# Attention values with V as the stationary operand, and the division by the softmax sums moved to GpSimd

**Profile.** How to read it: one execution, slowest core, us unless ns; L and a number is a source line. 1 busy time by engine, 2 the same in 40 slices (tenths; PEclk the granted TensorE clock), 3 DMA queues, 4 the chain that set the end, 5 groups by cost and what they waited for, 6 DMA issues and landing times.

```text
span 644.1 us, 13583 instructions
## 1 busy us (share of the span) xinstructions
PE 579.9 (90%) x4580; PEld 552.6 (86%) x4580; DVE 446.5 (69%) x1777; ACT 348.9 (54%) x991; POOL 287.3 (45%) x404
## 2 busy tenths in 40 slices
PE   1739868899999999999999999999999999997964
PEld 1439757799999999999999999999999999996964
DVE  5594464478777877797679866897778766754852
ACT  2125857666755665566555675567566655531210
POOL 2379887827263545437452836092627300100001
PEclk9999978999999999999999999999999999997976
DMA  6080121000000000000000000000000000000000
GB/s 184 2 294 1 39 76 38 2 1 2 2 2 2 2 10 1 2 2 10 1 3 1 2 11 2 1 2 10 2 1 2 11 2 2 2 9 1 1 9 8
DMA packets 9076, 12.05 MB, mean 19 GB/s; under 512 B 664, under 2 KB 7080, under 8 KB 8880
## 3 DMA queue, kind: packets, MB, share of 16 engines
q1 hardware_dynamic: 9008, 11.19, 5.5%
HBM read 10.11 MB, written 1.07 MB: 17 GB/s over the span
## 4 chain that ended last, share of the span: by engine, by line
PE 61%; DVE 18%; ACT 8%; issue 7%; POOL 5%; DMA 1%; DVEq 0%; POOLq 0%; SPq 0%; ACTq 0%
PE bank_d L505 6%; PE bank_m L431 4%; PE bank_d L530 3%; DVE hid L1179 3%; PE bank_s L390 3%; PE bank_pv L415 3%; PE bank_pv L416 3%; PE bank_s L391 3%; PE bank_pv L414 3%; PE bank_g L362 3%; PE bank_m L377 3%; PE bank_g L364 2%; PE bank_g L363 2%; ACT prob L728 2%; PE bank_u L364 2%
## 5 line engine op out<-in xcount | busy, mean ns | idle before, releaser
L728 ACT ACTIVATE prob<-prob,s_min 128x129 f32<-128x129 f32 (+1 forms) x256 | 114.1, 448 | 69.8 <-DVE s_min L1009 69.8
L270 POOL TENSOR_TENSOR bias_b<-bias_all,mask_row 128x257 f32<-128x257 f32 x120 | 85.1, 709 | 65.1 <-DVE mask_row L1054 65.1
L1009 DVE CUSTOM_DVE_ANT_0 prob<-bank_s,bias_b 128x129 f32<-128x129 f32 (+1 forms) x256 | 81.1, 354 | 16.9 <-issue 16.8
L390 PE MATMUL bank_s<-kT_hi,qT 128*128 128x130 f32 (+1 forms) x256 | 77.4, 327 | 7.0 <-DVE s_min L1009 3.6
L505 PE MATMUL bank_d<-down,hid 128*128 128x128 f32 x576 | 76.8, 276 | 1.2 <-DVE acc L1202 1.0
L737 ACT ACTIVATE probT<-bank_pt 128x384 f32<-128x384 f32 x128 | 62.1, 485 | 25.4 <-PE bank_pt L401 25.4
L887 POOL TENSOR_TENSOR q_raw<-q_raw,rn 128x512 f32<-128x512 f32 x32 | 33.9, 1058 | 93.8 <-DVE rn L992 93.8
L391 PE MATMUL bank_s<-kT_lo,qT 128*128 128x130 f32 (+1 forms) x256 | 73.5, 287 | 0.0
L505 PEld LDWEIGHTS bank_d<-down,hid 128*128 128x128 f32 x576 | 70.0, 192 | 2.5 <-DVE acc L1202 2.5
L1179 DVE SCALAR_TENSOR_TENSOR hid<-act_g,bank_g 128x512 f32<-128x512 f32 x72 | 49.1, 682 | 27.8 <-ACT act_g L747 27.2
L1188 DVE TENSOR_TENSOR hid<-hid,bank_u 128x512 f32<-128x512 f32 x96 | 63.8, 664 | 3.3
(11 more groups left out here) (192 smaller groups left out, 1657.6 us busy)
## 6 DMA issues: line engine op xcount, KB each, us to landing
hid<-in_split SPq DMA_DIRECT2D x9, 295.0 KB, 2.9
bias_all<-bias_by_distance SPq DMA_DIRECT2D x4, 512.0 KB, 5.9
down<-in_down SPq DMA_DIRECT2D x1, 1984.0 KB, 11.3
out<-norm SPq DMA_DIRECT2D x8, 128.0 KB, 1.8
x_sb<-in_x SPq DMA_DIRECT2D x1, 896.0 KB, 8.9
bias_b<-in_split SPq DMA_DIRECT2D x1, 584.0 KB, 5.1
oT<-in_rows SPq DMA_DIRECT2D x1, 384.0 KB, 5.5
oT<-in_rows SPq DMA_DIRECT2D x1, 320.0 KB, 4.3
```

What stands on the lines that cost most here:

```text
L270: engine.tensor_tensor(bias_b[:, h, SB1:SB1 + S + 1], bias_all[:, h, :], mask_row[:, SB1:SB1 + S + 1], ALU.add)
L390: nc.tensor.matmul(dst, q[:, t * P:(t + 1) * P], kT_hi[:, at:at + w], start=True, stop=False)
L728: i = nc.scalar.activation(p[:, at:at + w], p[:, at:at + w], ACT.Exp, scale=-1.0, bias=s_min[:, h % 4, t:t + 1], accum_out=s_sum[:, t, h:h ...
L1009: i = V.tensor_tensor_reduce(out=prob[:, h % 4, at:at + w], in0=bank_s[h % 2][:, at:at + w], in1=bias_b[:, h, at:at + w], scale=1.0, scala ...
```

**Old kernel.**

- time, median of 3 runs: 644.73 us (644.72 to 645.73)
- the profiled execution: time, span: 645.92 us, 644.1 us
- busy TensorE, VectorE, ScalarE, GpSimd: 579.9, 446.5, 348.9, 287.3 us
- chain that ended last: PE 61%, DVE 18%, ACT 8%, issue 7%, POOL 5%
- in 280 to 346 us, about one turn: TensorE, VectorE, ScalarE, GpSimd busy: 65.39, 50.76, 40.91, 33.81 of 66 us
- granted TensorE clock there: 1.00 of full speed

**Computes.**

```python
q = (xn @ Wq).reshape(b, n, HEADS, DIM_HEAD).transpose(0, 2, 1, 3)
kv = xn @ Wkv
k, v = (kv[..., :DIM_HEAD], kv[..., DIM_HEAD:])
...                                  # a null key and value in front; l2norm and scales of q and k
sim = jnp.einsum('bhid,bjd->bhij', q, k) * SCALE
sim = sim + attn_bias                # causal and padding masks follow
attn = jax.nn.softmax(sim, axis=-1)
out = jnp.einsum('bhij,bjd->bhid', attn, v)
out = out.transpose(0, 2, 1, 3).reshape(b, n, HEADS * DIM_HEAD)
return ln(out @ Wout, g_out)
...                                  # then two mixtures of experts, and a layer norm
```

**Modification.** V becomes the stationary operand, once for the lower and once for the upper 64 columns of the array, and the transposed probabilities of two heads stream past, so that `bank_pv` holds the output of a pair of heads already transposed. ScalarE copies it, not yet scaled, to `oT` after each pair. The transposes of the output go. After eight heads VectorE inverts their sums; TensorE transposes these to 16 rows, ScalarE copies them out, one DMA stores them in DRAM and two load them back, each row repeated over 64 partitions, into `r_rep` (the space of `sq`). GpSimd then multiplies half of `oT` by it: the first half in step 11, the second in step 2 of the next turn. The output projection waits for the second.

```diff
+            def spread_sums(i, b):                      # SyncE
+                n = 2 * b + i
+                sp.wait_ge(m_free, m_use(f"RT{i}", b, parts(b)) + 1)
+                wait(sp, r_loaded, 32 * n)
...
+                sp.dma_start(r_dram, rT[:, i, :]).then_inc(r_stored, 16)
+                sp.wait_ge(r_stored, 16 * (n + 1))
+                wait(sp, o_scaled, n)
+                if i == 0 and parts(b)["pre"]:
+                    sp.wait_ge(ss_ready, (b + 2) * QROUNDS)
+                for j in range(2):
+                    src = bass.AP(rel_dram.tensor, j * HALF * REL, [[0, DH], [REL, HALF], [1, P]])
+                    sp.dma_start(r_rep[j * DH:(j + 1) * DH].rearrange("p g (t s) -> p (g t) s", t=T),
+                                 src).then_inc(r_loaded, 16)
...
-            def values(h, b):                           # TensorE
-                n = b * HEADS + h
-                pe.wait_ge(pt_copied, n + 1)
...
-                    wait(pe, on_ready, b * GROUPS + h // 4)
-                pt, o = probT[:, h % 2, :], (h % 4) * DH
-                out0 = bank_pv[:, o:o + DH]
-                out1 = bank_pv[:, 4 * DH + o:4 * DH + o + DH]
-                nc.tensor.matmul(out0, pt[:, 0:P], val[:, 0, :], start=True, stop=True)
-                nc.tensor.matmul(out1, pt[:, P:2 * P], val[:, 0, :], start=True, stop=False)
-                nc.tensor.matmul(out1, pt[:, 2 * P:3 * P], val[:, 1, :], start=False, stop=True).then_inc(pv_done, 1)
-
-            def o_transposes(g, bo, b, has):
...
+            def values(g, b):
+                n = b * PAIRS + g
+                pe.wait_ge(pt_copied, 2 * n + 2)
...
+                wait(pe, o_copied, n)
+                first, second = (probT[:, (2 * g + j) % 4, :] for j in range(2))
+                low, high = bank_pv[0:DH, 0:S], bank_pv[DH:P, 0:S]
+                nc.tensor.matmul(low, val[:, 0, :], first[:, 0:S], start=True, stop=False)
+                nc.tensor.matmul(high, val[:, 0, :], second[:, 0:S], start=True, stop=False)
+                nc.tensor.matmul(low[:, P:S], val[:, 1, :], first[:, S:S + P], start=False, stop=True)
+                nc.tensor.matmul(high[:, P:S], val[:, 1, :], second[:, S:S + P], start=False,
+                                 stop=True).then_inc(pv_done, 1)
+
+            def sums_transpose(i, b, has):
+                take_m(f"RT{i}", b, has)
+                pe.wait_ge(sum_ready, 2 * b + i + 1)
+                nc.tensor.transpose(bank_m[0:T * HALF, 0:P], r_sum[:, i],
+                                    ident).then_inc(m_full, 1)
...
             def out_projection(b, has):
                 take_m("WO", b, has)
+                pe.wait_ge(o_scaled, 2 * b)
...
             def copy_o(g, b, has):                      # ScalarE
-                copy_m(f"OT{g}", b, has,
-                       oT[:, 2 * g:2 * g + 2, :].rearrange("p j (t s) -> p (j t) s", t=T)).then_inc(m_free, 1)
+                act.wait_ge(pv_done, b * PAIRS + g + 1)
+                if g == 0 and has["moe"]:
+                    act.wait_ge(m_full, m_use("WO", b, has) + 1)
+                nc.scalar.activation(oT[:, g, :].rearrange("p (t s) -> p t s", t=T), each_reversed(bank_pv[:, 0:S]),
+                                     ACT.Copy).then_inc(o_copied, 1)
...
+            def scale_o(i, b):                          # GpSimd
+                pool.wait_ge(o_copied, b * PAIRS + (i + 1) * PAIRS // 2)
+                pool.wait_ge(r_loaded, 32 * (2 * b + i + 1))
+                o = oT[:, i * PAIRS // 2:(i + 1) * PAIRS // 2, :]
+                nc.gpsimd.tensor_tensor(o, o, r_rep[:], ALU.mult).then_inc(o_scaled, 1)
+
             def turn(b, has):
                 for h in range(HEADS):
+                    if has["moe"] and h == 2:
+                        scale_o(1, b - 1)
+                    if has["att"] and h == 11:
+                        scale_o(0, b)
                     if has["pre"]:
                         batch_mask(h, b)
...
-            def normalise_values(g, b):                 # VectorE
-                dve.wait_ge(pv_done, b * HEADS + 4 * g + 4)
-                V.reciprocal(r_sum[:], s_sum[:, :, 4 * g:4 * g + 4]).then_inc(sum_ready, 1)
-                dve.wait_ge(sum_ready, b * GROUPS + g + 1)
-                V.tensor_tensor(on[:, g % 2].rearrange("p t (h d) -> p t h d", h=4),
-                                bank_pv[:].rearrange("p (t h d) -> p t h d", t=T, h=4),
-                                r_sum[:, :, :, None].broadcast_to([P, T, 4, DH]), ALU.mult).then_inc(on_ready, 1)
+            def invert_sums(i, b):
+                dve.wait_ge(p_ready, b * HEADS + (i + 1) * HALF)
+                V.reciprocal(r_sum[:, i].rearrange("p (j g t) -> p t g j", j=2, t=T),
+                             s_sum[:, :, i * HALF:(i + 1) * HALF].rearrange("p t (g j) -> p t g j", j=2)
+                             ).then_inc(sum_ready, 1)
```

More of the change, by code:

```diff
@@ L20 @@
 GROUPS = HEADS // 4
+HALF = HEADS // 2
 E = 8
@@ L59 @@
 REL = S + P
-M_ALL = [("QP2", "att"), ("QP3", "att"), ("XT", "pre"), ("Q0", "pre"), ("OT3", "moe"), ("Q1", "pre"), ("WO", "moe"),
-         ("Q2", "pre"), ("QP4", "att"), ("QP5", "att"), ("Q3", "pre"), ("KV", "pre"), ("OT0", "att"), ("QP6", "att"),
-         ("QP7", "att"), ("OT1", "att"), ("QP0", "pre"), ("KT", "pre"), ("QP1", "pre"), ("OT2", "att")]
+M_ALL = [("QP2", "att"), ("QP3", "att"), ("XT", "pre"), ("Q0", "pre"), ("Q1", "pre"), ("WO", "moe"), ("Q2", "pre"),
+         ("QP4", "att"), ("QP5", "att"), ("Q3", "pre"), ("KV", "pre"), ("RT0", "att"), ("QP6", "att"), ("QP7", "att"),
+         ("QP0", "pre"), ("KT", "pre"), ("QP1", "pre"), ("RT1", "att")]
 Q_AT = {1: 0, 2: 1, 3: 2, 5: 3}
@@ L126, in each_reversed @@
 def each_reversed(ap):
-    return bass.AP(ap.tensor, ap.offset + P - 1, [list(ap.ap[0]), [P, 4], [-1, P]])
+    return bass.AP(ap.tensor, ap.offset + P - 1, [list(ap.ap[0]), [P, ap.free_size() // P], [-1, P]])
 def wait(eng, sem, value):
@@ L202, in build @@
         s_min, s_sum = sb("s_min", [P, 4, T]), sb("s_sum", [P, T, HEADS])
-        probT = sb("probT", [P, 2, 3 * P])
-        r_sum = sb("r_sum", [P, T, 4])
-        on = sb("on", [P, 2, T, 4 * DH])
+        probT = sb("probT", [P, 4, 3 * P])
+        r_sum = sb("r_sum", [P, 2, T * HALF])
+        rT = sb("rT", [T * HALF, 2, P])
         oT = sb("oT", [P, PAIRS, S])
@@ L228, in build @@
         stage_head = later[:, 0:HEAD]
-        cond_rep = on[0:DH].rearrange("p a t d -> p (a t d)").rearrange("p (b n) -> p b n", b=B)
+        cond_rep = probT[0:DH].rearrange("p a s -> p (a s)")[:, 4 * P:4 * P + B * P].rearrange("p (b n) -> p b n", b=B)
+        r_rep = sq[:].rearrange("p a s -> p (a s)").rearrange("p (g s) -> p g s", s=S)
+        r_dram = bass.AP(rel_dram.tensor, 0, [[REL, T * HALF], [1, P]])
         stage = [hid[:, 0:PIECE], hid[:, PIECE:2 * PIECE]]
@@ L297, in build @@
         s_full, s_read, p_ready = sem("s_full"), sem("s_read"), sem("p_ready")
-        pt_full, pt_copied, pv_done, on_ready = sem("pt_full"), sem("pt_copied"), sem("pv_done"), sem("on_ready")
+        pt_full, pt_copied, pv_done, o_copied = sem("pt_full"), sem("pt_copied"), sem("pv_done"), sem("o_copied")
+        r_stored, r_loaded, o_scaled = sem("r_stored"), sem("r_loaded"), sem("o_scaled")
         yn_ready = sem("yn_ready")
@@ L318, in _ @@
         def _(sp):
+            def spread_sums(i, b):
+                n = 2 * b + i
+                sp.wait_ge(m_free, m_use(f"RT{i}", b, parts(b)) + 1)
+                wait(sp, r_loaded, 32 * n)
+                if n == 0:
+                    for g in range(GROUPS):
+                        sp.wait_ge(bias_loaded[g], 16)
+                sp.dma_start(r_dram, rT[:, i, :]).then_inc(r_stored, 16)
[7 more added lines that the diff above has]
+                                 src).then_inc(r_loaded, 16)
             sp.dma_start(cols[:], cols_in).then_inc(ld_small, 16)
@@ L347, in _ @@
                 sp.dma_start(stage[c % 2][:, 0:b - a], split_in[:, a:b]).then_inc(ld_piece[c], 16)
+                if c in (3, 7):
+                    spread_sums(c // 4, 0)
             out_v = out.rearrange("b (t p) d -> b p t d", p=P)
@@ L353, in store @@
                 sp.dma_start(out_v[m], norm[:]).then_inc(out_stored, 16)
-            for m in range(B):
-                store(m)
+            for b in range(1, B + 2):
+                if b < B:
+                    for i in range(2):
+                        spread_sums(i, b)
+                if b >= 2:
+                    store(b - 2)
             sp.wait_ge(out_stored, 16 * B)
@@ L401, in p_transposes @@
                 nc.tensor.transpose(bank_pt[:, 2 * P:3 * P], p[:, SB1 + P:SB1 + 2 * P], ident).then_inc(pt_full, 1)
-            def values(h, b):
-                n = b * HEADS + h
-                pe.wait_ge(pt_copied, n + 1)
-                if h == 0:
+            def values(g, b):
+                n = b * PAIRS + g
+                pe.wait_ge(pt_copied, 2 * n + 2)
+                if g == 0:
```

(57 more changed lines are left out.)

**Estimate beforehand.** The prediction took TensorE to be the bound in the steady turns and summed 645 - 8 - 15 - 9 + 2 + 22 = 637 us, range 617 to 664, with chances faster 0.56, same 0.05, slower 0.39.

**Outcome.** The edit cost 4.6% of the run time.

The change makes the kernel slower: 674.88 us (median of 4 runs, 671.42 to 676.38) against 644.73 us, a ratio of 1.046 (95% interval 1.0417 to 1.0503).

What follows compares the result with a forecast made beforehand.

Steps and rivals of the forecast that it cites:

- values: In the steady turns, a pair of heads on two array halves: 8.4 us per turn against 9.4, saving 8 us in all.
- transposes: 128 transposes of the output removed from TensorE, worth about 15 us.
- waits that go: TensorE's waits of 6.0 us for the bank and 3.1 us before the output transposes disappear.
- small transposes: Sixteen small transposes come back on TensorE, costing 2 us.
- the projection waiting for GpSimd: The output projection waits about 3.2 us for GpSimd's second scaling in each of seven turns, 22 us.
- the DMA of the sums: Before GpSimd's second scaling: the sums' transfer should land before that scaling ends, near 318.5; no cost was added.
- GpSimd's product of 1024 columns: GpSimd's second scaling, ahead of the output projection: about 2.1 us, where 512 columns take 1.04 us.
- the engine that was put aside as not the bound: VectorE was said to lose work but not to be the bound; no time was booked for it.
- the order low, low, high, high: Record order assumed within a pair, letting only neighbours overlap; hence 8.4 us per turn, between 5.6 overlapped and 11.2 serial.
- The rival named for a slower end: Array halves don't overlap at all: values cost 1.8 us more per turn, about 659 us; slower overall was given 0.39.

**Why the prediction was wrong.**

It forecast 637 us, somewhat faster, from 645 - 8 (values) - 15 (transposes) - 9 (waits that go) + 2 (small transposes) + 22 (the projection waiting for GpSimd). Measured were 674.88.

**The main cause.** The output projection waits 3.7 us in a steady turn for GpSimd's second scaling, which stands in its program behind the mask, two heads' bias and the residual; and in this wait, or about 1 us behind it, TensorE's granted clock falls from 1.00 to 0.50, so that the projection takes 5.4 to 6.2 us instead of 3.7. Wait and slow records come to 24.2 + 13.7 = 37.9 us in all. With that scaling moved ahead of the mask and nothing else changed, the kernel takes 641.75 us instead of 674.88: 33 us hang on the place of one instruction.

**The wait itself was right.** Forecast were 22 us in seven turns, behind the mask; the trace shows 24.2 us in seven, 21.2 of them in six turns behind the mask. The seventh is the last sequence, where GpSimd waited for the DMA of the sums, which the forecast took to land in time; that the count came out at seven is luck. GpSimd's product of 1024 columns took 2.34 us, not the 2.1 worked out from one of 512.

**The step that failed first: the clock was taken for constant.** The sum priced the wait and then let the projection run at its old pace. The projection's records took 43.6 us instead of 29.9, 13.7 us more. With transposes of no use in the place of the wait the clock stayed at 1.00, the projection at 3.8 us, and the kernel took 667.99 us, 7 us less, although TensorE did more.

**The second step that failed, and the larger: waits were only taken off.** Two waits of 9 us, for a bank and before the transposes of the output, were booked as gone, and nothing for new ones. They are gone, but 6 us of them lay ahead of the first projection; a steady turn had only 0.6 us of idle time to give. TensorE's idle time rose by 39.7 us (64.2 to 103.9); without the projection's 24.2 that is 15.5 us more, where 9 less were forecast. Of these 15.5 us 4.4 lie ahead of the first projection, and 1.4 to 1.8 in each of the seven stretches from one projection to the next. A steady turn now idles for 2.2 us beside the projection's wait, 1.9 of them for VectorE (1.0 for one tile, `acc`), against 0.6 before: TensorE, with less to do, runs into the engine that was put aside as not the bound. With all scaling left out it idled for 1.56 us in a turn. In the first turn SyncE, which also starts the loads of the weights, stood for 12.2 us until it could store the sums, with pieces of the weights behind it in its order, and the first projection began at 124.4 us instead of 116.8. With those DMAs behind later pieces, and the second scaling moved, it began at 119.55 instead of 124.02, and the time fell from 641.75 to 637.43. With the first scaling also moved behind GpSimd's work on the next queries it was 634.74. How much of the 15.5 us each new wait is worth by itself stays open beyond these runs.

**What the values save was under-estimated, not over.** The forecast put the halves of the array midway between overlapped and serial, 1 us saved per turn, since it took the records of a pair to run in the order low, low, high, high. In the trace their starts alternate (low 320.51, high 320.51, low 320.77, high 320.78), and the halves overlap: a pair takes 0.80 us, and 1.45 us when both heads go through the same half. Some 0.1 us more goes in front of and behind the pair, an estimate from the starts of the records, since neighbours of 128 columns otherwise start 0.11 us apart and these 0.2: with the gap in front a pair costs 0.9 us instead of 1.18, 2.2 us less per turn, an estimate too, where 1 was forecast. The Trainium skill, "TensorEngine Tiling (Array Packing)", Key Properties, says that changing the tiling mode drains the engine. The gaps would fit that, but no run tests it: in the kernel before 0.20 us instead of 0.12 also lie between two starts (308.43 to 308.63) where the weights stay 128 columns wide. The rival named for a slower end, halves that don't overlap, was therefore not what happened, though the time it gave, 659 us, lay on the right side.

**The books.** By the page the span grew by 28.8 us: idle time + 39.7, the projection's slow records + 13.7, and all other busy time of TensorE - 24.6, for which the forecast had - 21. The last would have been larger, but ahead of the first projection TensorE was busy for 76.20 us against 75.80 before although it had less to do, at a granted clock of 0.89 against 0.96.

**What to carry to other kernels.**

Taking work off the engine that bounds a kernel pays only if what is put elsewhere is ready in time: ask where in the other engine's program the new instruction stands, and what the instructions in front of it wait for. Here the same scaling cost 33 us more behind a wait of 10 us than ahead of it. Price a new wait of TensorE with the slower clock behind it, and look in the order of the engine that starts the DMAs for what a new transfer, with the waits in front of it, holds back (12.2 us here). An engine that isn't the bound can become the one waited for once the bound has less to do: book new waits as well as those that go.

**What the runs showed of the hardware that was not expected.**

- Two fp32 matmuls with 64 columns of weights, on the two halves of the array, start within 10 ns and run together, record by record, with starts in the order low, high, low, high: 0.80 us for a pair against 1.45 us on one half, 1.8 times as fast.
- The granted clock can fall in or just behind a single wait, and not each time alike: with the change it fell within three of five waits of 3.7 us, and behind the other two only some 1.1 us into the next work. With both heads on one half five waits lasted 3.03 to 3.04 us; three projections behind them took 5.21 to 5.44 us, and two 3.81 at a clock of 1.00. Where transposes filled the same time it stayed at 1.00.
